# A graph layer and a gated feed-forward layer on one core: full-height edge sums, five scatters per group, and a new order at both starts

## The chip, the cores and the metric

One core of one Trainium2 chip runs the kernel. The metric is the device time of one execution in microseconds (us). The time before is the median of three runs.

## The reference

`x` is 50000 x 256 in float32, with 50000 edges (`src`, `dst`, sorted by `dst` as drawn). The first layer is a graph layer, the second a gated feed-forward layer; both add to `x` and both start with a layer norm.

```python
xn = layernorm(x)
agg = segment_sum(xn[dst], src, num_segments=N)        # edge_index = stack([src, dst])
cnt = segment_sum(ones, src, num_segments=N)
x = x + xn @ W1.T + b1 + (agg / max(cnt, 1)) @ W2.T + b2
xn = layernorm(x)
shared = mlp(xn, sW1, sb1, sW2, sb2, sW3, sb3)         # 256 -> 256 -> 128 -> 256, relu
experts = 4 x mlp(xn, eW1, eb1, eW2, eb2, eW3, eb3)    # 256 -> 128 -> 64 -> 256, relu
gates = softmax(xn @ gW + gb); w = softmax(top2(gates))
x = x + shared + sum of the 2 chosen experts * w
```

## The kernel before

The rows are cut into 100 groups of 500 (`NG`, `GN`); in a group, row `4p + s` sits on partition `p` (125 of them) in sub-block `s` (4 of them). Products are done in split float32: each operand as a high part (`_hi`) and the rest (`_lo`), three products for two. Each engine runs a program of its own, in the order written; semaphores tie them together. DMAs are issued by SP (loads), ACT (stores of y and z) and POOL (indirect ones). The program has two stages with a barrier between them.

**First stage** (the first block; its loop runs `g` over the 100 groups on every engine). It makes `y = xn W1 + bias` and `z = xn W2` of each group and stores both in device memory, and it sorts the edges into a table.

- SP (L297 to L362): loads of the edges, x, the weights, then per group `load_x(g + 6)`; ten DMAs of 400 KB that fill the table with an empty value (`NFILL`, two in each of the first five groups); the feed-forward weights at `g` = 20 and constants at `g` = 24.
- DVE: `stats(m)` gives mean and variance of groups 2m and 2m + 1 (`a_var`), `neg_bias(m)` needs the result of POOL's `rstd(m)`, `low(g)` makes `xT_lo`, `count_chunk(k)` numbers the edges by running counts (5 chunks in 4 groups), `slots(b)` turns them into places in the table for 20 scatters.
- POOL (L365 to L413): `rstd(m)` (L374), and 400 indirect DMAs `scatter(e)` (L386), which write 125 edges each. From group `G_SCAT` = 8 it issues 4.5 scatters per group, three of them ahead of the group's `rstd` (every second group has one, `rstd(g // 2 + 2)`), so that the last is in group 96. After them come the table's loads, `edges_onehots` of group 0, and `gather` of group 0, which needs every z in memory.
- ACT: `norm(g)` (needs `neg_bias`), the high parts, the evictions `half_rows`, the stores.
- PE: `transposes(g + 1)`, then `rows_of(g, s)`: 13 matmuls each (L721: the bias, a product of `two_ones` with `bias_r`, whose rows 0 and 32 hold the high and the low part; L725), and `gather_counts`. At the start stand 16 transposes of the edge arrays (L752), then `transposes(0)`.

In DVE's code of the first stage `stats(0)` (L570) stands ahead of the work on `dst`, the bias and the weights' low part (L571 to L590), then come `stats(1)`, `low(0)`, and `neg_bias(1)` (L601).

**Second stage** (`step_tensor` and the like; one step per group, of which three groups are in work at a time). For group `g` POOL gathers the rows of z named in the table (5 chunks of 128 edges, L165), makes their one-hot matrices (`e_oh`, L177); PE sums them into the four sub-blocks by matmul; DVE adds y and x and makes the statistics; POOL makes `l2_rstd` (L1502); then the feed-forward layer follows. In the table, chunks 0, 1 and half of chunk 2 hold the edges of sub-blocks 0 and 1, the rest those of sub-blocks 2 and 3 (`WINDOW`). So `sum_edges` takes chunks 0, 1 or 3, 4 for a sub-block, and `sum_middle` takes chunk 2: two matmuls of 64 rows side by side, one on partitions 0 to 63 for sub-block `a`, one on 64 to 127 for sub-block `2 + a`. In `step_pool` the order is gather of `i + 4`, one-hots of `i + 3`, `l2_rstd` of `i + 2`; in step -2 the gather comes last.

Of the kernel before, what the change touches and what calls it, by code (L numbers as in the profile page):

```python
# [12 lines left out]
P = 128  # L13
# [45 lines left out]
NSC = 8  # L59
WINDOW = ((0, 2), (0, 2), (0, NS), (2, NS), (2, NS))  # L60


def build(nc, x, src, dst, w1t, w2t, b12, wl1, bl1, wl2, bl2, wl3, b3, gw, gb,
          ident, iota, codes, selg, tie, out, y_d, z_d, code_d, tab_d, tabx_d,
          agg_x, cnt_x):
    with ExitStack() as ctx:
# [114 lines left out]
        with ExitStack() as c1:  # L181
# [11 lines left out]
            with ExitStack() as c0:  # L193
# [13 lines left out]
                st_bh = sb("st_bh", [1, D], F32R, c0)  # L207
                b3_hi = sb("b3_hi", [NB3, D], F32R, c0)
# [43 lines left out]
                s_bs = sem("bias_ready")  # L252
                s_fillset = sem("fill_set")
# [42 lines left out]
                with nc.Block() as block:  # L296
                    @block.sync  # L297
                    def _(sp):
                        def load_x(g):
                            if g >= XB:  # L300
                                sp.wait_ge(a_xn, NS * (g - XB) + NS)
                            for r in SPLIT:
                                sp.dma_start(xs[r, g % XB], x_v[g][r]).then_inc(s_x[g % XB], 16)

                        def load_codes(m):
                            if m >= 2:
                                sp.wait_ge(s_soh, 2 * CB4 * (m - 1))
                            row = code_d[CB4 * m:CB4 * (m + 1)].rearrange("k c -> (k c)")
                            sp.dma_start(codes_b[:, m % 2], row.partition_broadcast(NG))\
                              .then_inc(s_bc[m % 2], 16)  # L310

                        sp.dma_start(ei[:, 0], src).then_inc(s_src, 16)
                        load_x(0)
                        load_x(1)
                        sp.dma_start(st_w12[:, :, 0:D], w1t).then_inc(s_w12, 16)
                        sp.dma_start(st_w12[:, :, D:2 * D], w2t).then_inc(s_w12, 16)
                        sp.dma_start(st_b[:], b12.partition_broadcast(1)).then_inc(s_w12, 16)
                        sp.dma_start(ei[:, 1], dst).then_inc(s_dst, 16)
                        sp.dma_start(ident_sb[:], ident).then_inc(s_id, 16)
                        sp.dma_start(code2[:], codes).then_inc(s_c2, 16)  # L320
                        load_x(2)
                        load_x(3)
                        sp.wait_ge(s_code, 1)
                        sp.dma_start(code_d, code16[:]).then_inc(s_codest, 16)
                        load_x(4)
                        load_x(5)
                        sp.wait_ge(s_codest, 16)
                        load_codes(0)
                        load_codes(1)
                        blocks = 2  # L330
                        for g in range(NG):
                            if g + XB < NG:
                                load_x(g + XB)
                            if g == 0:
                                sp.wait_ge(s_fillset, 3)
                            if 2 * g < NFILL:
                                for k in (2 * g, 2 * g + 1):
                                    sp.dma_start(fill_v[0][:, k * FILL:(k + 1) * FILL], fill[:])\
                                      .then_inc(s_filled, 16)
                            if g == 20:  # L340
                                sp.dma_start(st_wl1[:], wl1).then_inc(s_wl, 16)
                                sp.dma_start(st_wl2[:], wl2).then_inc(s_wl, 16)
                                sp.dma_start(st_wl3[:], wl3).then_inc(s_wl, 16)
                            if g == 24:
                                sp.dma_start(st_gw[:], gw).then_inc(s_wl, 16)
                                sp.dma_start(st_b3[:], b3).then_inc(s_wl, 16)
                                sp.dma_start(st_sel[:], selg).then_inc(s_wl, 16)
                                sp.dma_start(iota_sb[:], iota).then_inc(s_cst, 16)
                                sp.dma_start(bl1_sb[:], bl1).then_inc(s_cst, 16)
                                sp.dma_start(bl2_sb[:], bl2).then_inc(s_cst, 16)  # L350
                                sp.dma_start(gb_sb[:], gb.partition_broadcast(P)).then_inc(s_cst, 16)
                                sp.dma_start(tie_sb[:], tie).then_inc(s_cst, 16)
# [12 lines left out]
                    def _(pool):  # L365
# [28 lines left out]
                        for g in range(NG):  # L394
                            if g >= G_SCAT:
                                n = min(EC, (g - G_SCAT) * 9 // 2)
                                m = min(EC, (g + 1 - G_SCAT) * 9 // 2)
                                for e in range(n, min(n + 3, m)):
                                    scatter(e)
                            if g % 2 == 0 and g + 4 < NG:  # L400
                                rstd(g // 2 + 2)
                            if g >= G_SCAT:
                                for e in range(n + 3, m):
                                    scatter(e)
# [11 lines left out]
                    def _(dve):  # L416
# [89 lines left out]
                        def low_weights(n):  # L506
# [27 lines left out]
                            elif n == 4:  # L534
# [14 lines left out]
                        dve.memset(two_ones[:].bitcast(F32), 1.0).then_inc(s_bs, 1)  # L549
# [20 lines left out]
                        stats(0)  # L570
# [8 lines left out]
                        neg_bias(0)  # L579
                        dve.wait_ge(s_w12, 16 * 3)  # L580
                        dve.tensor_tensor(st_bs[:], st_b[:, 0], st_b[:, 1], ALU.add).then_inc(s_bs, 1)
                        dve.wait_ge(s_bs, 4)
                        dve.tensor_copy(st_bh[:], st_bs[:]).then_inc(s_bs, 1)
                        dve.wait_ge(s_bs, 5)
                        dve.tensor_tensor(bias_r[32:33], st_bs[:], st_bh[:].bitcast(F32),
# [4 lines left out]
                                          ALU.subtract).then_inc(s_wlo, 1)  # L590
                        stats(1)
                        low(0)
# [8 lines left out]
                        neg_bias(1)  # L601
# [96 lines left out]
                    def _(pe):  # L698
# [46 lines left out]
                        pe.wait_ge(s_id, 16)  # L745
                        for a in range(4):
# [9 lines left out]
                        transposes(0)  # L756
                        pe.wait_ge(s_whi, 1)
                        pe.wait_ge(s_wlo, 1)
                        pe.wait_ge(s_bs, 7)
# [284 lines left out]
        with ExitStack() as c2:  # L1044
# [39 lines left out]
            def step_tensor(pe, i):  # L1084
# [18 lines left out]
                def sum_edges(k):  # L1103
                    s = S_ORDER[k]
                    cols_ = slice(s * SP_, (s + 1) * SP_)
                    for q in ((0, 1), (3, 4))[s // 2]:
                        pe.matmul(bank[2 + s][0:SP_, 0:DX], e_oh[:, q, cols_], e_hi[:, q, :],  # L1107
                                  start=q in (0, 3), stop=False)
                        pe.matmul(bank[2 + s][0:SP_, 0:D], e_oh[:, q, cols_], e_lo[:, q, :],  # L1109
                                  start=False, stop=False)  # L1110

                def sum_middle():
                    for a in range(2):
                        for part in range(2):
                            for s, r in ((a, slice(0, P // 2)), (2 + a, slice(P // 2, P))):
                                cols_ = slice(s * SP_, (s + 1) * SP_)
                                if part == 0:
                                    pe.matmul(bank[2 + s][0:SP_, 0:DX], e_oh[r, 2, cols_],  # L1118
                                              e_hi[r, 2, :], start=False, stop=False)
                                else:  # L1120
                                    pe.matmul(bank[2 + s][0:SP_, 0:D], e_oh[r, 2, cols_],  # L1121
                                              e_lo[r, 2, :], start=False,
                                              stop=True).then_inc(S["agg_done"], 1)
# [52 lines left out]
                if front:  # L1176
                    sum_edges(2)
                    sum_edges(3)
                    sum_middle()
# [312 lines left out]
            def step_pool(pool, i):  # L1492
                if (i + 4).exists() and i.c != -2:
# [10 lines left out]
                if i.c == -2:  # L1504
                    gather(pool, i + 4)
# [144 lines left out]
```

## Time and profile before

| | |
|---|---|
| median of 3 runs | 3192.42 us (3191.91 to 3192.6) |
| the profiled execution | 3191.91 us, its span 3190.4 us |
| PE busy | 3083.1 us, 97% of the span |
| PE weight loads busy | 2792.0 us, 88% |
| DVE busy | 2675.3 us, 84% |
| ACT busy | 1941.6 us, 61% |
| POOL busy | 1852.6 us, 58% |
| granted clock of TensorE, mean | 0.987 |

The first stage ends on PE at about 851 us, the second starts on it at about 870 us. Busy shares are means over two stages that have little in common, so each stage is to be read by itself. POOL's issuing time between two indirect DMAs (about 0.3 us) is not counted as busy.

### The profile page before, as it was taken

The numbers are of one execution on the slowest core, as the hardware profiler recorded it, in microseconds if no ns is written. First come the engines' busy times: TensorE is split into PE (matmuls) and PEld (weight loads), VectorE is DVE, ScalarE is ACT, GpSimd is POOL, SyncE is SP. The second block draws the span as 40 slices with busy tenths as digits, with TensorE's granted clock in tenths as the row PEclk, the third lists the DMA queues.
The fourth block names the chain that finished last, engine by engine and source line by source line (L and its number), as shares of the span: only waits on it lengthen the run. The fifth ranks groups of instructions, "written<-read, shape, count | busy, mean of one in ns | idle before, by whom it ended". The sixth has DMA issues, their size and how long they took to land.

```text
span 3190.4 us, 61476 instructions
## 1 busy us (share of the span) xinstructions
PE 3083.1 (97%) x20817; PEld 2792.0 (88%) x20817; DVE 2675.3 (84%) x7211; ACT 1941.6 (61%) x3507; POOL 1852.6 (58%) x1554
## 2 busy tenths in 40 slices
PE   7999999999789999999999999999999999999998
PEld 7999999999678888888888888888888888888887
DVE  8988888885288888888888888888888888888886
ACT  5655555656455656565656566666666666666665
POOL 1788888888665555555555555555555555555540
PEclk9999999999899999999999999999999999999999
DMA  7777677777533333333333333333333333333320
GB/s 244 222 218 204 198 204 199 201 194 205 151 103 100 87 98 88 97 89 94 92 93 92 92 91 90 94 89 97 86 99 85 100 86 101 85 100 86 98 79 27
DMA packets 201824, 387.38 MB, mean 121 GB/s; under 512 B 106671, under 2 KB 109821, under 8 KB 201506
## 3 DMA queue, kind: packets, MB, share of 16 engines
q1 hardware_dynamic: 133906, 226.02, 26.2%
q10 hardware_dynamic: 30800, 102.42, 10.0%
q0 software_dynamic: 36800, 54.95, 7.4%
q8 instruction: 168, 2.75, 0.4%
q14 instruction: 150, 1.23, 0.1%
HBM read 236.11 MB, written 161.00 MB: 124 GB/s over the span
## 4 chain that ended last, share of the span: by engine, by line
PE 71%; POOL 1%; DVE 1%; issue 0%; ACT 0%; DVEq 0%; POOLq 0%
PE acc L1138 25%; PE acc L1200 13%; PE acc L1097 12%; PE acc L1186 3%; PE acc L1107 3%; PE acc L1109 3%; PE acc L1162 3%; PE acc L1196 2%; PE acc L1154 1%; PE acc L1211 1%; PE acc L1118 1%; PE acc L1148 1%; PE acc L1121 1%; POOL e_oh L177 0%; POOL rows L165 0%
## 5 line engine op out<-in xcount | busy, mean ns | idle before, releaser
L165 POOL DMA_INDIRECT rows<-z_d,tab x500 | 571.2, 1142 | 616.2 <-DMA tab<-tab_d 476.6
L177 POOL TENSOR_SCALAR e_oh<-iota_sb,tab 128x250 fp32r<-128x250 f32 (+1 forms) x500 | 541.1, 1093 | 448.3 <-PE acc L1121 442.5
L1138 PE MATMUL acc<-x1T_hi,wl_hl 128*128 128x500 f32 x2400 | 665.1, 392 | 0.0
L386 POOL DMA_INDIRECT tab_d<-pair,idx x400 | 551.4, 1378 | 118.5 <-issue 111.1
L725 PE MATMUL acc<-w_hl,xT_hi 128*125 128x256 f32 x3200 | 574.9, 285 | 0.1
L1138 PEld LDWEIGHTS acc<-x1T_hi,wl_hl 128*128 128x128 f32 x2400 | 443.6, 188 | 83.7
L1200 PE MATMUL acc<-wl_hl,h_hi 128*125 128x256 f32 x2400 | 479.3, 282 | 0.0
L725 PEld LDWEIGHTS acc<-w_hl,xT_hi 128*125 128x125 f32 x3200 | 470.6, 190 | 0.3
L1401 DVE TENSOR_TENSOR h_lo<-h1f,h_hi 128x500 fp32r<-128x500 f32 x600 | 397.3, 676 | 47.2 <-ACT h_hi L1238 38.4
L1231 ACT ACTIVATE h1f<-acc,bl_sb 128x500 f32<-128x500 f32 x600 | 403.9, 673 | 14.2
L1200 PEld LDWEIGHTS acc<-wl_hl,h_hi 128*125 128x125 f32 x2400 | 392.2, 186 | 3.9
L1097 PE MATMUL acc<-h_hi,wl_hl 128*128 128x500 f32 x1200 | 384.6, 401 | 0.6 <-DVE h_lo L1401 0.5
L1238 ACT CAST h_hi<-h1f 128x500 fp32r<-128x500 f32 x600 | 365.7, 609 | 15.9
L1138 PE MATMUL acc<-x1T_lo,wl_hl 128*128 128x500 f32 x1200 | 368.2, 388 | 0.0
L1200 PE MATMUL acc<-wl_hl,h_lo 128*125 128x256 f32 x1200 | 336.9, 281 | 0.0
L725 PE MATMUL acc<-w_hl,xT_lo 128*125 128x256 f32 x1600 | 325.3, 285 | 0.1
L1258 ACT ACTIVATE ga<-z 125x16 f32<-125x16 f32 x100 | 21.6, 216 | 445.1 <-DVE z L1308 445.1
L1413 DVE TENSOR_TENSOR h_lo<-h2f,h_hi 128x500 fp32r<-128x500 f32 x300 | 203.1, 677 | 85.6 <-ACT h_hi L1254 81.6
L1138 PEld LDWEIGHTS acc<-x1T_lo,wl_hl 128*128 128x128 f32 x1200 | 226.3, 189 | 45.8
L725 PEld LDWEIGHTS acc<-w_hl,xT_lo 128*125 128x125 f32 x1600 | 249.7, 190 | 0.4 <-issue 0.2
L1097 PEld LDWEIGHTS acc<-h_hi,wl_hl 128*128 128x128 f32 x1200 | 211.1, 189 | 34.7 <-DVE h_lo L1401 1.3
L479 DVE TENSOR_TENSOR_SCAN cnt<-oh,cnt,zeros 100x500 f16<-100x500 f16 x198 | 237.8, 1242 | 0.0
(148 smaller groups left out, 6399.4 us busy)
## 6 DMA issues: line engine op xcount, KB each, us to landing
xs<-in_x SPq DMA_DIRECT2D x100, 448.0 KB
z_d<-zs ACTq DMA_DIRECT2D x100, 448.0 KB
y_d<-ys ACTq DMA_DIRECT2D x100, 448.0 KB
y_sb<-y_d SPq DMA_DIRECT2D x100, 448.0 KB
x_sb<-in_x SPq DMA_DIRECT2D x100, 448.0 KB
out<-x_sb SPq DMA_DIRECT2D x100, 448.0 KB
codes_b<-code_d SPq DMA_DIRECT2D x25, 390.6 KB
rows<-z_d,tab POOLq DMA_INDIRECT x500
```

The costliest lines, as they stand in the source:

```text
L165: pool.indirect_dma_start(out=rows[g.h][:, q, :], out_offset=None, in_=z_d, in_offset=bass.IndirectOffsetOnAxis(ap=tab[g.h][:, q, 0:1], ax ...
L177: pool.tensor_scalar(e_oh[:, q, w], iota_sb[:, w], tab[g.h][:, q, 1:2].bitcast(F32), None, ALU.is_equal).then_inc(S["e_oh_ready"], 1)
L386: pool.indirect_dma_start(out=tab_d, out_offset=bass.IndirectOffsetOnAxis(ap=idx[:, n:n + 1], axis=0), in_=pair[:, 2 * n:2 * n + ROW], in_ ...
L479: dve.tensor_tensor_scan(cnt16[:, k % 2, h, :], oh16[:, h, :], zeros16[:], before, ALU.add, ALU.add).then_inc(s_sv, 1)
L725: mm = pe.matmul(o, (xT_hi, xT_lo)[a][:, g % 2, f, cols_], w12_hl[:, w, f, wt], start=b == 4 and n == 0, stop=n == 5)
L1097: mm = pe.matmul(bank[t % 2][:, 0:GN], wl2_hl[:, w, 2 * t + e, :], (h1_hi, h1_lo)[a][:, 2 * t + e, :], start=n == 0, stop=n == 5)
L1138: mm = pe.matmul(bank[L1_BANKS[t]][:, 0:GN], wl1_hl[:, w, f, t * P:(t + 1) * P], (x1T_hi, x1T_lo)[a][:, f, :], start=n == 0, stop=n == 5)
L1200: mm = pe.matmul(o, (h2_hi, h2_lo)[a][:, t, cols_], wl3_hl[:, w, t, :], start=False, stop=n == 3 * H2T - 1)
L1231: act.activation(h1f[t % NF1][:], bank[L1_BANKS[t]][:, 0:GN], ACT.Relu, bias=bl1_sb[:, t:t + 1]).then_inc(S["h1_relu_ready"], 1)
L1238: act.copy(h1_hi[:, t, :], h1f[t % NF1][:]).then_inc(S["h1_hi_ready"], 1)
L1401: dve.tensor_tensor(h1_lo[:, t, :], h1f[t % NF1][:], h1_hi[:, t, :].bitcast(F32), ALU.subtract).then_inc(S["h1_lo_ready"], 1)
L1413: dve.tensor_tensor(h2_lo[:, t, :], h2f[t][:], h2_hi[:, t, :].bitcast(F32), ALU.subtract).then_inc(S["h2_lo_ready"], 1)
```

## The change

Five edits. (1) In the sums over edges the half-height pairs are gone; each sub-block takes three full chunks (0, 1, 2 or 2, 3, 4), so 24 full-height matmuls stand for 16 full-height ones and 8 of half height. (2) POOL issues 5 scatters per group in the place of 4.5, two of them ahead of `rstd`. (3) In `step_pool` the gather comes first in step -2 too. (4) At the start, DVE does `stats(0)` behind the work on `dst`, bias and weights, `neg_bias` right behind its `stats`; PE does `transposes(0)` ahead of the 16 transposes of the edge arrays; the low part of the bias is made in a row of its own and moved to row 1 of `bias_r` by a DMA, on which PE waits ahead of its loop. (5) SP loads `codes` and the identity earlier, and issues all ten fills, the bias's row, the feed-forward weights and the constants in one run ahead of its loop.

```diff
+PER_G = 5
@@ SP
 sp.dma_start(ei[:, 0], src).then_inc(s_src, 16)
+sp.dma_start(code2[:], codes).then_inc(s_c2, 16)
 load_x(0)
 load_x(1)
 ...
 sp.dma_start(st_b[:], b12.partition_broadcast(1)).then_inc(s_w12, 16)
+sp.dma_start(ident_sb[:], ident).then_inc(s_id, 16)
 sp.dma_start(ei[:, 1], dst).then_inc(s_dst, 16)
-sp.dma_start(ident_sb[:], ident).then_inc(s_id, 16)
-sp.dma_start(code2[:], codes).then_inc(s_c2, 16)
 ...
 load_codes(0)
 load_codes(1)
+sp.wait_ge(s_fillset, 3)
+for k in range(NFILL):
+    sp.dma_start(fill_v[0][:, k * FILL:(k + 1) * FILL], fill[:]).then_inc(s_filled, 16)
+sp.wait_ge(s_bs, 7)
+sp.dma_start(bias_r[1:2].bitcast(F32), st_bl[:].bitcast(F32)).then_inc(s_row, 16)
+sp.dma_start(st_wl1[:], wl1).then_inc(s_wl, 16)
 ...
+sp.dma_start(tie_sb[:], tie).then_inc(s_cst, 16)
 blocks = 2
 for g in range(NG):
     if g + XB < NG:
         load_x(g + XB)
-    if g == 0:
-        sp.wait_ge(s_fillset, 3)
-    if 2 * g < NFILL:
-        for k in (2 * g, 2 * g + 1):
-            sp.dma_start(fill_v[0][:, k * FILL:(k + 1) * FILL], fill[:])\
-              .then_inc(s_filled, 16)
-    if g == 20:
 ...
@@ POOL
 if g >= G_SCAT:
-    n = min(EC, (g - G_SCAT) * 9 // 2)
-    m = min(EC, (g + 1 - G_SCAT) * 9 // 2)
-    for e in range(n, min(n + 3, m)):
+    n = (g - G_SCAT) * PER_G
+    for e in range(n, min(n + 2, EC)):
         scatter(e)
 if g % 2 == 0 and g + 4 < NG:
     rstd(g // 2 + 2)
 if g >= G_SCAT:
-    for e in range(n + 3, m):
+    for e in range(n + 2, min(n + PER_G, EC)):
         scatter(e)
@@ DVE
-dve.memset(two_ones[:].bitcast(F32), 1.0).then_inc(s_bs, 1)
+dve.memset(two_ones[:].bitcast(F32), 0.0).then_inc(s_bs, 1)
 ...
-stats(0)
 dve.wait_ge(s_dst, 16)
 ...
-neg_bias(0)
 dve.wait_ge(s_w12, 16 * 3)
 dve.tensor_tensor(st_bs[:], st_b[:, 0], st_b[:, 1], ALU.add).then_inc(s_bs, 1)
 dve.wait_ge(s_bs, 4)
+dve.memset(two_ones[0:2].bitcast(F32), 1.0).then_inc(s_bs, 1)
 dve.tensor_copy(st_bh[:], st_bs[:]).then_inc(s_bs, 1)
-dve.wait_ge(s_bs, 5)
-dve.tensor_tensor(bias_r[32:33], st_bs[:], st_bh[:].bitcast(F32),
+dve.wait_ge(s_bs, 6)
+dve.tensor_tensor(st_bl[:], st_bs[:], st_bh[:].bitcast(F32),
                   ALU.subtract).then_inc(s_bs, 1)
 ...
 dve.tensor_tensor(w12_hl[:, 1], st_w12[:], w12_hl[:, 0].bitcast(F32),
                   ALU.subtract).then_inc(s_wlo, 1)
+stats(0)
+neg_bias(0)
 stats(1)
+neg_bias(1)
 low(0)
 ...
-neg_bias(1)
 dve.wait_ge(s_c2, 16)
@@ PE
 pe.wait_ge(s_id, 16)
+transposes(0)
 for a in range(4):
 ...
-transposes(0)
 pe.wait_ge(s_whi, 1)
 pe.wait_ge(s_wlo, 1)
-pe.wait_ge(s_bs, 7)
+pe.wait_ge(s_bs, 8)
+pe.wait_ge(s_row, 16)
@@ second stage, step_tensor
-    for q in ((0, 1), (3, 4))[s // 2]:
+    chunks = [q for q in range(EQ) if WINDOW[q][0] <= s < WINDOW[q][1]]
+    for q in chunks:
         pe.matmul(bank[2 + s][0:SP_, 0:DX], e_oh[:, q, cols_], e_hi[:, q, :],
-                  start=q in (0, 3), stop=False)
-        pe.matmul(bank[2 + s][0:SP_, 0:D], e_oh[:, q, cols_], e_lo[:, q, :],
-                  start=False, stop=False)
-
-def sum_middle():
 ...
+                  start=q == chunks[0], stop=False)
+        mm = pe.matmul(bank[2 + s][0:SP_, 0:D], e_oh[:, q, cols_], e_lo[:, q, :],
+                       start=False, stop=q == chunks[-1])
+    mm.then_inc(S["agg_done"], 1)
 ...
     sum_edges(3)
-    sum_middle()
@@ second stage, step_pool
-if (i + 4).exists() and i.c != -2:
+if (i + 4).exists():
     gather(pool, i + 4)
 ...
-if i.c == -2:
-    gather(pool, i + 4)
```

## Rows read from the trace of the kernel before

**Rows 1.** The stretches of two stages: us, then busy us (x instructions) of PE, PEld, DVE, ACT, POOL, clock, DMA.

```profile
112.16:821.33 709.17, 661.51 (x5768) 654.48 (x5767) 580.05 (x1522) 428.70 (x846) 596.20 (x421) 0.97 0.73 201
920.00:3160.00 2240.00, 2238.83 (x13691) 1965.44 (x13689) 1940.77 (x5271) 1398.30 (x2447) 1159.51 (x1052) 1.00 0.33 90
```

**Rows 2.** The waits of the whole execution: us in total, times, longest.

```profile
POOL a_rstd L374 <- DVE a_var L442: 80.0, 7, 18.5
...
DVE a_nb L450 <- POOL a_rstd L374: 64.5, 37, 3.8
```

**Rows 3.** POOL in order of time, first stage and its end.

```profile
112.16 2.71 POOL L374 TENSOR_TENSOR a_rstd<-a_var,half_neg 125x8 f32<-125x8 f32 x1
...
775.92 1.68 POOL L374 TENSOR_TENSOR a_rstd<-a_var,half_neg 125x8 f32<-125x8 f32 x1
...
821.33 1.67 POOL L374 TENSOR_TENSOR a_rstd<-a_var,half_neg 125x8 f32<-125x8 f32 x1
823.23 1.25 POOL L386 DMA_INDIRECT tab_d<-pair,idx  x1 [0.24 <-issue]
...
836.73 1.19 POOL L386 DMA_INDIRECT tab_d<-pair,idx  x1 [0.30 <-issue]
...
855.76 1.14 POOL L165 DMA_INDIRECT rows<-z_d,tab  x1 [7.00 <-DMA z_d<-zs]
```

**Rows 4.** PE in order of time, from the first stage to the second.

```profile
850.68 0.40 PE L725 MATMUL acc<-w_hl,xT_hi 128*125 128x256 f32 x2
...
869.84 0.55 PE L1107 MATMUL acc<-e_hi,e_oh 128*125 128x258 f32 x1 [18.67 <-DVE e_lo L1343]
```

**Rows 5.** The steady state of the second stage on PE, one pass in order of time.

```profile
1162.92 0.28 PE L1107 MATMUL acc<-e_hi,e_oh 128*125 128x258 f32 x1
1163.04 0.28 PE L1109 MATMUL acc<-e_lo,e_oh 128*125 128x256 f32 x1
1163.25 0.39 PE L1118 MATMUL acc<-e_hi,e_oh 64*125 64x258 f32 x2
...
1163.92 0.72 PE L1186 MATMUL acc<-x1T_hi,gw_hl 128*128 128x500 f32 x2
```

**Rows 6.** The second stage's start, all engines in order of time.

```profile
874.88 5.59 POOL L177 TENSOR_SCALAR e_oh<-iota_sb,tab 128x250 fp32r<-128x250 f32 x5 [0.53 <-PE acc L1121]
...
880.45 1.04 POOL L1502 TENSOR_TENSOR l_rstd<-l_var,half_neg 125x4 f32<-125x4 f32 x1
...
881.69 1.15 POOL L165 DMA_INDIRECT rows<-z_d,tab  x1 [0.20 <-issue]
...
883.19 1.38 DVE L1432 TENSOR_SCALAR x1n_sb<-x_sb,l_mv,l_rstd 125x256 f32<-125x256 f32 x4
```

**Rows 7.** The first 24 us, all engines in order of time.

```profile
8.99 2.70 DVE L430 BATCH_NORM_STATS2 a_st<-xs 125x6 f32<-125x256 f32 x8
...
10.33 1.04 ACT L666 CAST w_hl<-st_w 128x1024 fp32r<-128x1024 f32 x1 [8.08 <-DMA st_b<-in_b]
...
12.27 0.17 DVE L442 TENSOR_SCALAR a_var<-a_mv 125x8 f32<-125x8 f32 x1
...
12.91 4.00 PE L752 MATMUL acc<-ident_sb,flat 100*125 100x100 f32 x16 [12.91 <-DVE flat L572]
...
16.26 1.20 DVE L589 TENSOR_TENSOR w_hl<-st_w,w_hl 128x1024 fp32r<-128x1024 f32 x1
16.40 0.67 SPq L309 DMA_DIRECT2D codes_b<-code_d  x2
...
17.10 1.93 PE L705 MATMUL acc<-ident_sb,xn 125*128 125x125 f32 x8 [0.19 <-ACT xn L640]
...
23.70 0.56 PE L721 MATMUL acc<-bias_r,two_ones 128*125 128x256 f32 x1
```

**Rows 8.** The ten fill DMAs, time from issue to landing.

```profile
DMA to landing us min/median/max: 4.4/7.9/9.9
```

**Rows 9.** One stretch of the start; columns as in rows 1, last the GB/s.

```profile
24.00:28.00 4.00, 4.00 (x28) 4.00 (x27) 3.92 (x12) 2.55 (x5) 0.00 (x0) 1.00 1.03 362
```

More of the change, by code:

```diff
@@ L207, in build @@
                 st_bh = sb("st_bh", [1, D], F32R, c0)
+                st_bl = sb("st_bl", [1, D], F32R, c0)
                 b3_hi = sb("b3_hi", [NB3, D], F32R, c0)
@@ L252, in build @@
                 s_bs = sem("bias_ready")
+                s_row = sem("bias_row_moved")
                 s_fillset = sem("fill_set")
@@ L329, in _ @@
                         load_codes(1)
+                        sp.wait_ge(s_fillset, 3)
+                        for k in range(NFILL):
+                            sp.dma_start(fill_v[0][:, k * FILL:(k + 1) * FILL], fill[:])\
+                              .then_inc(s_filled, 16)
+                        sp.wait_ge(s_bs, 7)
+                        sp.dma_start(bias_r[1:2].bitcast(F32), st_bl[:].bitcast(F32)).then_inc(s_row, 16)
+                        sp.dma_start(st_wl1[:], wl1).then_inc(s_wl, 16)
+                        sp.dma_start(st_wl2[:], wl2).then_inc(s_wl, 16)
+                        sp.dma_start(st_wl3[:], wl3).then_inc(s_wl, 16)
+                        sp.dma_start(st_gw[:], gw).then_inc(s_wl, 16)
+                        sp.dma_start(st_b3[:], b3).then_inc(s_wl, 16)
+                        sp.dma_start(st_sel[:], selg).then_inc(s_wl, 16)
+                        sp.dma_start(iota_sb[:], iota).then_inc(s_cst, 16)
+                        sp.dma_start(bl1_sb[:], bl1).then_inc(s_cst, 16)
+                        sp.dma_start(bl2_sb[:], bl2).then_inc(s_cst, 16)
+                        sp.dma_start(gb_sb[:], gb.partition_broadcast(P)).then_inc(s_cst, 16)
+                        sp.dma_start(tie_sb[:], tie).then_inc(s_cst, 16)
                         blocks = 2
@@ L333, in _ @@
                                 load_x(g + XB)
-                            if g == 0:
-                                sp.wait_ge(s_fillset, 3)
-                            if 2 * g < NFILL:
-                                for k in (2 * g, 2 * g + 1):
-                                    sp.dma_start(fill_v[0][:, k * FILL:(k + 1) * FILL], fill[:])\
-                                      .then_inc(s_filled, 16)
-                            if g == 20:
[L341 to L352, printed above, removed]
                             if blocks < NCH // CB4 and CB4 * (blocks - 1) <= last_chunk(g) + 1:
@@ L1105, in sum_edges @@
                     cols_ = slice(s * SP_, (s + 1) * SP_)
-                    for q in ((0, 1), (3, 4))[s // 2]:
+                    chunks = [q for q in range(EQ) if WINDOW[q][0] <= s < WINDOW[q][1]]
+                    for q in chunks:
                         pe.matmul(bank[2 + s][0:SP_, 0:DX], e_oh[:, q, cols_], e_hi[:, q, :],
-                                  start=q in (0, 3), stop=False)
-                        pe.matmul(bank[2 + s][0:SP_, 0:D], e_oh[:, q, cols_], e_lo[:, q, :],
-                                  start=False, stop=False)
-                def sum_middle():
[L1113 to L1123, printed above, removed]
+                                  start=q == chunks[0], stop=False)
+                        mm = pe.matmul(bank[2 + s][0:SP_, 0:D], e_oh[:, q, cols_], e_lo[:, q, :],
+                                       start=False, stop=q == chunks[-1])
+                    mm.then_inc(S["agg_done"], 1)
                 if back:
```

## The prediction, written before the changed kernel was run

> **What bounds the kernel now.** I read the busy shares by stage first, then the waits, then each engine in order of time around the places that the diff touches. A mean over the span says "PE 97%", but the stages differ [rows 1]. In the second, PE is busy 2238.8 of 2240 us, so each us added to or taken from PE's stream there counts in full, 100 times over. In the stretch of the first stage between two `rstd` (112.16 to 821.33 us) PE is busy 661.5 of 709.2 us, and something else sets the pace.
>
> That something is POOL. It waited for the variance that `rstd` needs 80.0 us in all but in 7 waits only, and these lie ahead of the scatters; DVE waited for POOL's `a_rstd` 37 times, 64.5 us [rows 2]. From 112.16 us to the last scatter's end at 837.92 POOL does nothing but scatters and `rstd`, one behind the other [rows 3]. Its busy 596 of 709 us [rows 1] hides this, as 0.30 us of issue between two scatters is not counted. Between the two `rstd` stand 42 pairs of groups: 42 x 9 = 378 scatters and 42 `rstd`. An `rstd` with its issue takes 1.90 us (821.33 to 823.23), so a scatter takes (709.17 - 42 x 1.90) / 378 = 1.665 us, a pair of groups 16.9 us. Late in the stage the scatter itself is 1.19 + 0.30 = 1.49 us and the pair (821.33 - 775.92) / 3 = 15.1 us [rows 3]; earlier something on DVE or in the queues stretches it.
>
> The last scatter is not what the second stage waits for: it ends at 837.9, PE's last row product at about 851, and POOL's first gather starts at 855.76, released by the store of z [rows 3, 4]. PE then starts the second stage at 869.84.
>
> **The change, part by part.** Sum against the profiled execution's own 3191.91 us (span 3190.4 and 1.5 around it); the median of the runs is 0.5 above it.
>
> *Edge sums, +19 us.* A full-height matmul takes one slot of 0.12 us (1162.92 to 1163.04). The last full one starts at 1163.04 and so gives way at 1163.16; the next work after the eight half-height ones starts at 1163.92 [rows 5]. They cost 0.76 us: four slots for four pairs (0.48), and about 0.28 for changing height and back (the first pair starts 0.09 late, for one). In their place come 8 full slots, 0.95 to 0.96 us. Difference 0.19 us, times 100 groups. DVE's weight is unchanged, and nothing hides it, as PE never rests. Bounds: 0.16 (slots at 0.115) to 0.28 us (if the bubble ahead of L1186 stays), so 16 to 28 us. The Trainium skill (TensorEngine Tiling (Array Packing), Overview) puts row tiling at "Up to 2×": by that the pairs would take half of 0.95 us and the edit would cost 47 us; the trace has 0.76, since the change of height is in it, and the trace decides.
>
> *Five scatters per group, +55 us.* The work of POOL does not shrink; it is packed into 80 groups in the place of 89. `rstd(7)` (group 10) is the first that POOL gives without a pause. From the one before it POOL now has 10 scatters and not 9 to do: 112.16 + 1.7 = 113.8. From there to `rstd(46)` in group 88, the first behind which no scatters stand, are 388 scatters and 39 `rstd`: 388 x 1.665 + 39 x 1.90 = 720 us, so it starts at 834. In the kernel before `rstd(46)` starts at 775.92 [rows 3], 58 us sooner. Behind it the new kernel is freer: PE's 60 matmuls a group at 0.12 us make 7.1 to 7.2, against 7.57 us (half of 15.1) under scatters. Before, PE ended 851 - 821.3 = 29.7 us after `rstd(49)` [rows 3, 4]; for `rstd(46)`, with six groups more, 29.7 + 6 x 7.2 = 73 against the 75 that the trace has. Net 58 - 2 = 56; if the stretching of scatters (64 us in all over the 709) belongs to DVE's work, which stays the same, and not to each scatter, it is 54. I take 55. PE has room for that: a pair asks 10 x 1.665 + 1.9 = 18.6 us of POOL and at most 661.5 / 42 = 15.7 of PE [rows 1]. The early end of the scatters brings nothing at the handover, where z's store is last. That `rstd` stands behind two scatters and not three, and that scatters would wait for `slots`, cost nothing: `slots(b)` is made two groups ahead, and POOL is the late one. Bounds 45 to 65, the upper one if the clock's dips (below) reach the path.
>
> *The start, +12 us.* DVE reaches `stats(0)` at 8.99 and ends its variance at 12.44; the chain behind it, to 17.46 (5.0 us), now goes ahead of it. That chain needs `dst`, which had landed by 12.44, and as it was issued just behind the bias that released ACT at 10.33, hardly before 10.5 [rows 7]. So `stats(0)` ends at 19 to 21 and not at 12.4, and with it `rstd`, `norm`, `transposes(0)` (17.10): 24 to 25.5. Then PE still has the 16 transposes, which now run in one block ahead of `transposes(1)` (4.0 us before, partly waiting), and 2 us of `transposes(1)`: first row product at about 32, not 23.70: +8. But PE now waits for the bias's row too, and that DMA stands behind all ten fills. The codes are issued at 16.40 (free to go once `code16` is stored), the fills from 17.1. In the trace such a small transfer takes its turn: the bias, 2 KB, issued behind x of two groups and the weights, released ACT only at 10.33 [rows 7]. From 16.40 the queue owes x of groups 4 and 5 and the codes (1.8 MB by their shapes) and then the fills (4.1 MB); a stretch with fills in it moved 362 GB/s [rows 9], so 5 and 11.3 us, to 32.7, with the way to memory about 34, then `transposes(1)`: 36. That is +12. Bounds: +7 (row early, DVE's chain done at 15.6) and +17 (three quarters of that rate). The fills spread out took 7.9 us each to land [rows 8], which shows the queue standing. The Trainium skill (DMA: Bandwidth & Descriptors, Queues, rings and completion order) says that completion is "not FIFO per issuing engine"; a row that overtakes the fills would make this +8 and not +12, but the same section lets a semaphore rise only after the earlier writes of its own DMA engine. The shift is not swallowed later: everything up to the first scatter is paced by DVE and PE. The early weights and constants (2 MB by their shapes) stand ahead of `load_x(6)` and end at about 40 us, x of group 6 by 45 (an estimate by the same rate, with the stores beside it); `stats(3)`, three groups of 7 us behind the first row product, asks for it at about 56. The `two_ones` edit changes contents alone.
>
> *Gather first in step -2, +4 us.* Before, POOL did the one-hots at 874.88, `l2_rstd` at 880.45, then the gather (five at 1.3 us, 6.5) [rows 6]. Now the gather stands ahead of both: one-hots at 881.2, `l2_rstd` ends at 887.7 and not at 881.5. DVE, busy with `e_lo` till then, made x1n at 883.19, so PE's first transposes slip by 4.5 us. The rows of group 2 come 6.5 us sooner and nobody asks for them. Nothing in front of PE is ahead enough to swallow it; bounds 0 and +6.2.
>
> *No cost:* the constants that moved from groups 20 and 24 lie beside a stretch that POOL holds.
>
> Sum: 19 + 55 + 12 + 4 = 90 us. 3191.9 + 90 = 3282 us.
>
> **Rivals.**
> - *POOL is late, not full (faster).* What DVE waits for could be the place of `rstd` behind three scatters; it is now behind two, so each pair gains up to 1.67 us, 42 x 1.67, at most the 64.5 us that DVE waits in all [rows 2], and packing costs nothing. Then 3192 - 64 + 35 = 3163. It decides once it gives back over 35 us. Against it: POOL has no gap in which to be early [rows 3]. 2%.
> - *Scatters get cheaper when others are slowed.* If a scatter falls halfway to 1.49 us, 388 x 0.087 = 34 us come back: 3248. The stretched ones come while DVE counts, and the counting remains. 10%.
> - *TensorE's clock goes into the path.* The granted clock is 0.97 in the long stretch [rows 1], at 2.4 GHz so it spends a small part at 1.2 GHz. PE will now stand 18.6 - 15.7 = 2.9 us per pair, over twice as long as now (1.2). The lower level must cost over 2.9 us a pair to show; at 4 us it adds 39 x 1.1 = 43 us: 3325. 10%.
> - *The sums are not dearer* (the change of height costs nothing that the full slots don't): 3263, 4%.
> - *The row overtakes the fills:* 3278; inside my range.
>
> **How the numbers follow.** My sum 74%, of which its own range is 3262 to 3300 (bounds of all four terms do not fall together). The 8 in 10 range leaves out the first rival and half of the third, and takes in the second: 3243 to 3312. Changes within 0.2% (6.4 us) are what a measurement can't tell from none. Slower: 0.97; same: 0.01; faster: 0.02.
>
> **What would show it.** In the changed trace: from 125 us on pairs of `rstd` 18.5 us apart, to about 845; scatters over there, and PE at 7.2 us per group afterwards; PE's last row product at about 918; first row product at 36 us, released by a DMA; 24 sum matmuls in 2.9 us in the second stage where now 2.7 are used, a pass longer by 0.19 us; x1n of group 0 about 4.5 us later after PE's start. I am wrong if the `rstd` spacing stays at 17 us, if POOL shows waits for the variance in the middle of the stage, or if PE's clock in it falls much below 0.9.

## The result, and where the time went

The changed kernel takes 3266.89 us (median of 4 runs, 3265.14 to 3270.93) against 3192.16 us (3188.20 to 3192.60, 4 runs) for the kernel before: 1.0239 times as long, 95% interval 1.0221 to 1.0256. The forecast was 3282 us, with 3243 to 3312 as the range. The profiled execution took 3267.08 us, its span 3265.5; the span of the profile before was 3190.4, so 75.1 us have to be found.

I followed them along PE and POOL. Line numbers of the changed kernel differ a little: `rstd` is L375, the scatters are L387, the gathers L166, the one-hots L178, the row products L722 and L726, the full-height sums L1110 and L1112. First the two stages, in the columns of [rows 1]:

```profile
126.51:846.16 719.65, 643.64 (x5399) 638.30 (x5399) 557.15 (x1450) 400.05 (x785) 603.36 (x428) 0.92 0.68 185
1000.00:3200.00 2200.00, 2200.00 (x13448) 1960.48 (x13448) 1909.58 (x5191) 1374.08 (x2404) 1138.85 (x1051) 1.00 0.34 92
```

PE, full in the second stage as before, now rests 76 of 720 us in the first, where it rested 48 of 709 [rows 1]. The waits say for whom (us in total, times, longest):

```profile
DVE a_nb L450 <- POOL a_rstd L375: 141.0, 42, 7.6
...
POOL a_rstd L375 <- DVE a_var L442: 125.7, 10, 20.9
```

DVE's wait for POOL has doubled [rows 2]. POOL's own three added waits for the variance are no sign of room in the middle. They stand behind the last scatter, as POOL in order of time shows:

```profile
107.67 1.70 POOL L375 TENSOR_TENSOR a_rstd<-a_var,half_neg 125x8 f32<-125x8 f32 x1 [11.88 <-DVE a_var L442]
...
126.51 1.70 POOL L375 TENSOR_TENSOR a_rstd<-a_var,half_neg 125x8 f32<-125x8 f32 x1
...
846.16 1.67 POOL L375 TENSOR_TENSOR a_rstd<-a_var,half_neg 125x8 f32<-125x8 f32 x1
854.60 1.64 POOL L375 TENSOR_TENSOR a_rstd<-a_var,half_neg 125x8 f32<-125x8 f32 x1 [6.77 <-DVE a_var L442]
869.47 1.64 POOL L375 TENSOR_TENSOR a_rstd<-a_var,half_neg 125x8 f32<-125x8 f32 x1 [13.23 <-DVE a_var L442]
883.12 1.64 POOL L375 TENSOR_TENSOR a_rstd<-a_var,half_neg 125x8 f32<-125x8 f32 x1 [12.00 <-DVE a_var L442]
888.39 5.08 POOL L178 TENSOR_SCALAR e_oh<-iota_sb,tab 128x250 fp32r<-128x250 f32 x5 [3.64 <-DMA tab<-tab_d]
920.63 1.17 POOL L166 DMA_INDIRECT rows<-z_d,tab  x1 [27.15 <-DMA z_d<-zs]
```

`rstd(7)` to `rstd(46)` take 719.65 us, 18.45 a pair of groups. The three behind it follow after 8.4, 14.9 and 13.7 us, at DVE's and PE's pace, and POOL is idle 27 us before its first gather, which waits for z as it did before [rows 3]. PE at the handover:

```profile
915.54 0.40 PE L726 MATMUL acc<-w_hl,xT_hi 128*125 128x256 f32 x2
...
934.68 0.55 PE L1110 MATMUL acc<-e_hi,e_oh 128*125 128x258 f32 x1 [18.64 <-DVE e_lo L1333]
```

So the second stage starts 934.68 - 869.84 = 64.8 us later than in [rows 4]. Of that, 107.67 - 95.48 = 12.2 us are there already at `rstd(6)`, which has only the first two scatters ahead of it (three in the kernel before):

```profile
95.48 1.70 POOL L374 TENSOR_TENSOR a_rstd<-a_var,half_neg 125x8 f32<-125x8 f32 x1 [10.38 <-DVE a_var L442]
```

The other 52.6 us are the packing. This split is good to some 3 us: in the eight traces of this document whose start is that of the kernel before, `rstd(6)` begins between 95.48 and 98.91, at 97.0 on average. The remaining 75.1 - 64.8 = 10.3 us fall between the stage's first sums and its first long run of layer 1. In the chain of work that ended last, that run is in the kernel before

```profile
918.55 8.15 PE acc L1138 x36
```

and in the changed one

```profile
993.65 8.16 PE acc L1129 x36
```

so the way to it takes 59.0 us (from 934.68) where it took 48.7 (from 869.84). Next to nothing is left for the sums. One row of a pass, layer 3's first matmul, gives the pass in the steady stage, here for the kernel before:

```profile
1256.48 0.28 PE L1196 MATMUL acc<-b_r,wT_r 128*125 128x256 f32 x1
...
3018.93 0.28 PE L1196 MATMUL acc<-b_r,wT_r 128*125 128x256 f32 x1
```

and for the changed one:

```profile
1263.12 0.29 PE L1186 MATMUL acc<-b_r,wT_r 128*125 128x256 f32 x1
...
3026.45 0.29 PE L1186 MATMUL acc<-b_r,wT_r 128*125 128x256 f32 x1
```

Both pairs are 77 passes apart: 22.889 and 22.900 us a pass, 0.01 us for 0.19 forecast.

### The profile page after: what moved, and what is told of

It reads as the page before. It is cut to its first block, busy times and chain, and to the rows that moved or that the text cites. A ratio compares the mean times of both kernels' runs of the same rounds, so it can differ in the third digit from the quotient of the medians.

```text
span 3265.5 us, 61478 instructions
## 1 busy us (share of the span) xinstructions
PE 3104.3 (95%) x20817; PEld 2846.7 (87%) x20817; DVE 2673.0 (82%) x7212; ACT 1944.1 (60%) x3507; POOL 1831.9 (56%) x1554
## 4 chain that ended last, share of the span: by engine, by line
PE 70%; DVE 0%; ACT 0%; DMA 0%; POOL 0%; issue 0%; SPq 0%; POOLq 0%; DVEq 0%
PE acc L1129 25%; PE acc L1190 13%; PE acc L1099 12%; PE acc L1110 4%; PE acc L1112 4%; PE acc L1176 3%; PE acc L1153 3%; PE acc L1186 1%; PE acc L1145 1%; PE acc L1201 1%; PE acc L1139 1%; DMA tab<-tab_d 0%; POOL e_oh L178 0%; POOL rows L166 0%; ACT h2f L1234 0%
## 5 line engine op out<-in xcount | busy, mean ns | idle before, releaser
L166 POOL DMA_INDIRECT rows<-z_d,tab x500 | 568.1, 1136 | 645.2 <-DMA tab<-tab_d 486.0
L178 POOL TENSOR_SCALAR e_oh<-iota_sb,tab 128x250 fp32r<-128x250 f32 (+1 forms) x500 | 522.6, 1056 | 470.2 <-PE acc L1112 466.5
L387 POOL DMA_INDIRECT tab_d<-pair,idx x400 | 555.0, 1387 | 118.9 <-issue 104.7
L726 PE MATMUL acc<-w_hl,xT_hi 128*125 128x256 f32 x3200 | 586.6, 289 | 0.0
L726 PEld LDWEIGHTS acc<-w_hl,xT_hi 128*125 128x125 f32 x3200 | 483.2, 195 | 0.0
L1228 ACT CAST h_hi<-h1f 128x500 fp32r<-128x500 f32 x600 | 365.6, 609 | 15.9
L726 PE MATMUL acc<-w_hl,xT_lo 128*125 128x256 f32 x1600 | 331.2, 290 | 0.0
L1110 PE MATMUL acc<-e_hi,e_oh 128*125 128x258 f32 x1200 | 293.0, 283 | 18.6 <-DVE e_lo L1333 18.6
L1112 PE MATMUL acc<-e_lo,e_oh 128*125 128x256 f32 x1200 | 292.3, 283 | 0.0
L726 PEld LDWEIGHTS acc<-w_hl,xT_lo 128*125 128x125 f32 x1600 | 256.3, 195 | 0.0
```

Source lines behind the costliest of these rows:

```text
L166: pool.indirect_dma_start(out=rows[g.h][:, q, :], out_offset=None, in_=z_d, in_offset=bass.IndirectOffsetOnAxis(ap=tab[g.h][:, q, 0:1], ax ...
L178: pool.tensor_scalar(e_oh[:, q, w], iota_sb[:, w], tab[g.h][:, q, 1:2].bitcast(F32), None, ALU.is_equal).then_inc(S["e_oh_ready"], 1)
L387: pool.indirect_dma_start(out=tab_d, out_offset=bass.IndirectOffsetOnAxis(ap=idx[:, n:n + 1], axis=0), in_=pair[:, 2 * n:2 * n + ROW], in_ ...
L726: mm = pe.matmul(o, (xT_hi, xT_lo)[a][:, g % 2, f, cols_], w12_hl[:, w, f, wt], start=b == 4 and n == 0, stop=n == 5)
L1112: mm = pe.matmul(bank[2 + s][0:SP_, 0:D], e_oh[:, q, cols_], e_lo[:, q, :], start=False, stop=q == chunks[-1])
L1228: act.copy(h1_hi[:, t, :], h1f[t % NF1][:]).then_inc(S["h1_hi_ready"], 1)
```

## The experiments

The first four kernels do one part of the change each, on one chip with 22 runs of the kernel before (median 3193.21 us).

**The scatters alone.**

```diff
-n = min(EC, (g - G_SCAT) * 9 // 2)
-m = min(EC, (g + 1 - G_SCAT) * 9 // 2)
-for e in range(n, min(n + 3, m)):
+n = (g - G_SCAT) * PER_G
+for e in range(n, min(n + 2, EC)):
     scatter(e)
 ...
-for e in range(n + 3, m):
+for e in range(n + 2, min(n + PER_G, EC)):
     scatter(e)
```

> Only the five scatters per group, two of them ahead of rstd. Theory (POOL is full from the first scatters to the last): pairs of rstd about 18.6 us apart in place of 16.9 up to group 88, rstd of pair 46 near 833 us in place of 776, PE's row products end 53 to 55 us later, 3245 to 3247 us. Rival (POOL is late, not full, and the place of rstd behind three scatters is what costs): faster, 3128 to 3192 us.

Measured: 3243.11 us, ratio 1.0155 (1.0139 to 1.0170), so 50 us, the larger part of the whole. The edit does two things, the packing and the place of `rstd` behind two scatters in the place of three; they were not run apart. That the time rose rules out the place as what costs.

**The sums alone.** `sum_edges` over all of a group's chunks at full height, no `sum_middle`.

> Only the edge sums of the change (three full-height chunks per sub-block). Theory of the prediction: eight half-height matmuls took 0.76 us and eight full ones take 0.95, so a pass of the second stage is 0.19 us longer, 3211 us in all. Theory after the comparison of the two traces: what leads into and out of the half-height pairs cost more than I counted (a bubble inside the sums and a slower first matmul behind them), so a pass is longer by 0.01 to 0.02 us, 3193 to 3194 us. Rival: the passes were kept at 22.9 us by another engine in both kernels; then the sums alone also change nothing, but PE would show idle time in a pass.

Measured: 3192.72 us, ratio 0.9999 (0.9990 to 1.0008). The edit costs nothing that can be measured. Its own trace has 22.90 us a pass too (77 passes from 1263.47 to 3026.74), which bears out the pass above.

**The start alone.** The order of SP's, DVE's and PE's work in the first 35 us and the bias's row by its own DMA.

> Only the edits of the start (order on DVE, PE and SP, the bias's row moved by a DMA, fills and weights in one run). Theory: the first row product at 37 to 38 us in place of 23.7, the pass through the first stage unchanged behind it, +12 to +14 us, 3204 to 3206 us. Rival (the shift is taken up again before the scatters begin, or the fills issued at once help the queue later): less than +6 us.

Measured: 3204.36 us, ratio 1.0033 (1.0021 to 1.0045): 11 us.

**The gather alone.**

```diff
-if (i + 4).exists() and i.c != -2:
+if (i + 4).exists():
     gather(pool, i + 4)
 ...
-if i.c == -2:
-    gather(pool, i + 4)
```

> Only the gather put first in step -2. Theory of the prediction: one-hots and l2_rstd wait for the 6.5 us of the gather, +4 us, 3196 us. Theory after the traces: the gather also waits for the table of group 2, which is issued behind the y and x loads of two groups and lands some 10 us after its issue, so x1n of group 0 comes about 12 us later and the whole is +10 us, 3202 us.

Measured: 3201.41 us, ratio 1.0023 (1.0014 to 1.0032): 8 us, twice the term. The four parts sum to 50 + 0 + 11 + 8 = 69 us where the whole has 75; the intervals, 3 to 5 us to either side on each, hold the difference.

Four more kernels went for the insides of these parts, again on one chip (before: 3190.87 us, 22 runs).

**Two changes of height instead of one.** The half-height matmuls stay, but in two blocks of four, one behind `sum_edges(2)` and one behind `sum_edges(3)`; the work is the same.

```diff
 sum_edges(2)
+sum_middle(0)
 sum_edges(3)
-sum_middle()
+sum_middle(1)
```

> The kernel before with its half-height pairs in two lots: those of sub-blocks 0 and 2 between the third and the fourth sub-block's full-height ones, those of 1 and 3 at the end. Same matmuls, one more change of height and back per pass. Theory (a change there and back costs about 0.3 us of PE's time, some of it in the matmul behind it): pass 0.25 to 0.35 us longer, 3217 to 3228 us. Rival (the change of height is covered, and the pass was equal for another reason): pass within 0.05 us, 3193 to 3198 us.

Measured: 3232.09 us, ratio 1.0126 (1.0110 to 1.0141), 41 us for 100 changes more, a little above what I expected. From the sums of one pass on PE, in the columns of [rows 5]:

```profile
1167.34 0.34 PE L1107 MATMUL acc<-e_hi,e_oh 128*125 128x258 f32 x1
1167.52 0.28 PE L1109 MATMUL acc<-e_lo,e_oh 128*125 128x256 f32 x1
...
1167.76 0.28 PE L1109 MATMUL acc<-e_lo,e_oh 128*125 128x256 f32 x1
1167.97 0.39 PE L1118 MATMUL acc<-e_hi,e_oh 64*125 64x258 f32 x2
1168.19 0.28 PE L1121 MATMUL acc<-e_lo,e_oh 64*125 64x256 f32 x2
1168.40 0.39 PE L1107 MATMUL acc<-e_hi,e_oh 128*125 128x258 f32 x1
1168.62 0.28 PE L1109 MATMUL acc<-e_lo,e_oh 128*125 128x256 f32 x1
```

Each switch costs twice: the first matmul of the new height (1167.97) starts 0.21 us behind the last (0.12 is a slot), and the next another 0.22 behind that. There and back is 0.09 + 0.10 + 0.09 + 0.10 = 0.38 us, and the measured pass is 23.28 us, 0.39 over the kernel before. The Trainium skill (TensorEngine Tiling (Array Packing), Key Properties) says that changing the tiling mode drains the TensorE; the trace agrees, and shows that the price does not end with the first matmul behind the switch.

**The start without the row's DMA.** As the start alone, but the low half of the bias stays where the kernel before has it, and PE waits for no row.

```diff
-pe.wait_ge(s_bs, 8)
-pe.wait_ge(s_row, 16)
+pe.wait_ge(s_bs, 7)
```

> The start edits, but the bias's low part made in place in row 32 as before, with no DMA of a row and no wait for it. Theory (DVE's order costs 8 us by itself, the row behind the fills the other 5 to 6): first row product at 31 to 33 us, 3200 us. Rival (the row's wait is the whole cost of the start): first row product near 24 us, 3193 us. Second rival (what costs is the run of fills in front of everything, row or not): 3204 us.

Measured: 3196.08 us, ratio 1.0017 (1.0008 to 1.0026): 5 us, so the row costs the other 6 (each time is known to 3 or 4 us). In the start alone PE has

```profile
26.02 1.90 PE L707 MATMUL acc<-ident_sb,xn 125*128 125x125 f32 x8 [26.02 <-ACT xn L642]
27.29 1.01 SPq L338 DMA_DIRECT2D bias_r<-st_bl  x1
27.71 3.53 PE L755 MATMUL acc<-ident_sb,flat 100*125 100x100 f32 x16
...
36.35 1.90 PE L707 MATMUL acc<-ident_sb,xn 125*128 125x125 f32 x8 [5.12 <-issue]
37.91 0.56 PE L723 MATMUL acc<-bias_r,two_ones 128*125 128x256 f32 x1
```

and without the row

```profile
25.71 1.90 PE L704 MATMUL acc<-ident_sb,xn 125*128 125x125 f32 x8 [25.71 <-ACT xn L639]
...
27.40 2.78 PE L752 MATMUL acc<-ident_sb,flat 100*125 100x100 f32 x16
...
30.44 1.05 PE L704 MATMUL acc<-ident_sb,xn 125*128 125x125 f32 x8 [0.26 <-ACT xn L639]
31.25 0.36 PE L720 MATMUL acc<-bias_r,two_ones 128*125 128x256 f32 x1
```

The 5 us of rest ahead of `transposes(1)` carry the label "issue", not a DMA. The label is a guess of the profile's, and the experiment corrects it: take the row away and the rest is gone. From its issue at 27.29 the row of 1 KB took 9 us to release PE. It was issued that late because SP issues its DMAs in order, and the ten fills ahead of the row took SP 8.8 us (18.46 to 27.24).

**The gather alone, its table loaded sooner.** In the step where SP fetches y and x of the first two groups, the table of group 2 goes ahead of those of the second.

```diff
+load_table(e, G(0, 2))
 load_y(e, G(0, 1))
-load_table(e, G(0, 2))
```

> The gather first in step -2, and SP's load of the table of group 2 ahead of the y and x loads of group 1 in place of behind them. Theory (5 to 6 of the 10 us are the table's late landing): the gather starts without the 8 us wait, the one-hots of group 1 some 4 to 6 us sooner than in the kernel with the gather alone, 3196 to 3199 us. Rival (the place of the gather is all): 3201 to 3202 us as with the gather alone.

Measured: 3195.49 us, ratio 1.0013 (1.0004 to 1.0022): 5 us where the gather alone has 8. POOL in the gather alone:

```profile
883.96 1.00 POOL L165 DMA_INDIRECT rows<-z_d,tab  x1 [8.06 <-DMA tab<-tab_d]
...
890.57 5.08 POOL L177 TENSOR_SCALAR e_oh<-iota_sb,tab 128x250 fp32r<-128x250 f32 x5
895.62 1.04 POOL L1502 TENSOR_TENSOR l_rstd<-l_var,half_neg 125x4 f32<-125x4 f32 x1
```

and with the table sooner:

```profile
881.71 6.25 POOL L177 TENSOR_SCALAR e_oh<-iota_sb,tab 128x250 fp32r<-128x250 f32 x5
887.93 1.04 POOL L1502 TENSOR_TENSOR l_rstd<-l_var,half_neg 125x4 f32<-125x4 f32 x1
```

From the stage's first sums to its first long run of layer 1 there are 59.6 us (871.39 to 931.02) in the first and 53.7 (868.95 to 922.66) in the second, against 48.7 in the kernel before: 10.9 us more, and 5.0 more. The wait of POOL's first gather for the table is 8.06 us in the first and still 1.92 in the second (at 875.38), and these 6.1 us are the difference between the two. The five gathers, 6.5 us of POOL in both, and the 1.9 us of wait make 8.4, of which 5.0 reach PE. The intervals of the two times overlap, so it is the traces that settle this.

**Packed the other way.** The scatters begin one group sooner and are spread thinner.

```diff
-G_SCAT = 8
+G_SCAT = 7
-(g - G_SCAT) * 9 // 2
+(g - G_SCAT) * 22 // 5
```

> The kernel before with scatters from group 7 on, 4.4 per group, so that POOL works in the gap in which it waited before group 8 and leaves more of them for the end. Theory (POOL sets the pace while it is full, so what it does earlier or later than the full stretch comes off): 9 scatters fewer between rstd of pair 6 and of pair 49, 10 to 15 us faster, 3178 to 3183 us. Rival (PE is as full as POOL, there is nothing to gain below 16.9 us per pair): 3190 to 3194 us.

Measured: 3181.28 us, ratio 0.9969 (0.9956 to 0.9981), 10 us less than before. The gap of 10.38 us in which POOL waited for the variance ahead of 95.48 now holds four more scatters, and the `rstd` behind them still starts at 95.94:

```profile
92.67 1.19 POOL L386 DMA_INDIRECT tab_d<-pair,idx  x1 [0.30 <-issue]
95.94 1.70 POOL L374 TENSOR_TENSOR a_rstd<-a_var,half_neg 125x8 f32<-125x8 f32 x1 [2.08 <-DVE a_var L442]
```

So far it was open whether five scatters a group cost POOL's time or their traffic in memory. Two kernels tell these apart, both built on the scatters alone (before on their chip: 3190.89 us). Both leave a fifth of the edges out of the table, so their output is not the layer's.

**A fifth of the scatters left out.**

```diff
 def scatter(n):
     ...
+    if n % 5 == 4:
+        return
```

> The scatters alone at five a group (3243 us as a pair of its own), but every fifth scatter is left out, so 320 of 400 edge columns are written and the table lacks a fifth of its edges. If POOL's turn of scatters sets the pace of the first stage, each pair of groups is two scatters shorter: 18.5 - 2 x 1.5 = 15.5 us between one rstd and the next, over some 39 pairs about 117 us off: 3126 us, and TensorE's own 14.4 us a pair is all but the limit. If something else of the pack sets it (TensorE or the x loads), the pair stays over 17 us and the time over 3190.

Measured: 3138.47 us, ratio 0.9837 (0.9820 to 0.9853), 12 us above the 3126 expected. From `rstd(7)` to `rstd(46)` there is one in 15.6 us (111.61 to 720.38, 39 pairs), against 18.4 with the scatters alone, and the window 112 to 700 us has PE full:

```profile
112.00:700.00 588.00, 581.12 (x5240) 575.09 (x5240) 542.54 (x1400) 380.85 (x753) 495.38 (x341) 1.00 0.78 221
```

POOL is no less full in this window: 495.4 us busy, and 87.7 of issue between scatters. The two engines now need the same time.

**A power in place of each scatter left out.**

```diff
     if n % 5 == 4:
+        pool.tensor_tensor(spare[:, ...], spare[:, ...], half_neg[0:SP_, :], ALU.pow)
         return
```

> As the run with every fifth scatter left out, but where one is left out POOL computes a 125x8 power into a spare tile (1.7 us in the rows of rstd, and the issue behind it). If what costs is POOL's own time, the pair of groups is again two steps of about 1.9 us longer: 15.5 + 3.8 = 19.3 us, and the time 3243 + 39 x 0.8 = about 3275 us. If what costs is the scatters' traffic (their 4 x 100 row writes on the DMA rings against loads and stores), it stays with the run that has a fifth fewer of them: about 3126 us.

Measured: 3260.32 us, ratio 1.0223 (1.0206 to 1.0240). The same traffic as the last kernel, and 122 us more. Against the kernel before on its own chip it is 69 us slower, where all 400 scatters are 50 slower. The traces have 39 pairs of 18.84 us against 18.43, 16 us or 0.2 for each of the 80 powers. The cost is POOL's time, not the traffic. I had expected 3275, with pairs of 19.3 us. POOL's groups between 112 and 700 us (busy, mean ns):

```profile
L395 POOL DMA_INDIRECT tab_d<-pair,idx x247 | 359.1, 1454 | 68.6 <-issue 67.2 <-DMA tab_d<-pair,idx 1.4
L389 POOL TENSOR_TENSOR spare<-spare,half_neg 125x8 f32<-125x8 f32 x61 | 106.5, 1746 | 1.5
```

A scatter is 1.45 us busy with 0.28 of issue ahead of it, the power 1.75 with 0.02: the two replace each other nearly one for one.

**The root on ScalarE.** This follows from the last two: give POOL nothing but scatters. In short (the subscripts and the waits are left out):

```diff
-pool.tensor_tensor(a_rstd, a_var, half_neg, ALU.pow)                     # POOL, between scatters
+act.activation(a_sd, a_var, ACT.Sqrt)                  # ACT, behind high(g + 1) of odd g
+dve.reciprocal(a_rstd, a_sd)                           # DVE, ahead of a_nb
-for g in range(NG): ...            # scatters shared out over the groups
+for e in range(EC):
+    scatter(e)
```

> The kernel before, but without POOL's 50 rstd: ScalarE takes a square root of the variance (125x8, some 0.3 us) behind its high parts of odd groups, VectorE a reciprocal (0.2 us and a wait on itself) ahead of a_nb, and POOL has only the 400 scatters, each as soon as its indices are there. If POOL's queue of scatters ahead of rstd is what holds the first stage, no group waits for POOL any more and the stage goes at what TensorE and VectorE need: 15.5 us a pair of groups, as in the run with a fifth fewer scatters, against 17.0, over 42 pairs with some 15 to 20 us more from the groups ahead of the first scatter staying as they are: the time is 3130 to 3145 us. If the scatters' traffic or VectorE were close behind, the pair stays at 16.5 or more and the time at 3170 to 3190. If ScalarE's change of function costs a table load of about 1.3 us twice a pair, ScalarE (429 of 709 us busy before) still has room for it.

Measured: 3155.00 us (3151.68 to 3159.34), ratio 0.9885 (0.9868 to 0.9901) against 3193.21 on its chip: the fastest kernel here that does the whole computation, 38 us under the one before, though 10 above what I expected. The first scatter starts no sooner (83.18, before 80.5), but with no `rstd` among them the scatters also fill the 10.38 us of waiting ahead of 95.48. ScalarE in order of time, with one root in about 16 us and no table load beside it (in the first stage there are two of 1.28 us, at 0.97 and at 12.71 ahead of the first root, and the next comes at 855.69, ahead of the first exponential):

```profile
399.43 0.58 ACT L640 CAST xT_hi<-acc 128x500 fp32r<-128x500 f32 x1
399.89 0.22 ACT L623 ACTIVATE a_sd<-a_var 125x8 f32<-125x8 f32 x1
400.00 2.08 ACT L631 ACTIVATE xn<-xs,a_nb,a_rstd 125x256 f32<-125x256 f32 x4
```

What takes POOL's place is PE with DVE close behind. POOL still issues one scatter behind the other, but nothing waits for them: it is idle 50 us before its first gather at 817.93. The window 200 to 400 us:

```profile
200.00:400.00 200.00, 195.71 (x1774) 193.99 (x1772) 193.23 (x504) 128.56 (x265) 163.13 (x121) 1.00 0.79 220
```

The roots run from 99.84 to 783.00, 43 pairs at 15.9 us where I had said 15.5. 43 x 0.4 = 17 us is the distance to the middle of what I expected.

## Why the prediction was right, and where it was not

- **What bounds the kernel: right, and shown.** POOL's queue sets the first stage: a fifth fewer scatters brought 102 us (the kernel with five a group is 50 above the kernel before on its chip, this one 52 below; I had said 117), and other work of about the same length took them away again. PE bounds the second: 0.39 us more a pass came out as 41 us over 100 passes.
- **Five scatters, 55 us: 52.6 in the trace, 50 by themselves.** `rstd(7)` to `rstd(46)` was worked out as 720 us and took 719.65. `rstd(46)` was forecast for 834 without the start's shift, and came at 846.16 - 12.2 = 834.0, closer than the 3 us above allow one to claim. The early end of the scatters gave nothing back at the handover, as z's store is last there. Of the 58.0 us by which `rstd(46)` was later, the last groups gave 5.4 back, not 3.
- **The start, 12 us: 12.2, partly by luck.** Forecast for the first row product 36, measured 37.62, so 13.9 later than 23.70 [rows 7]. The step "The shift is not swallowed later" did not hold in full. Against the 97.0 above, `rstd(6)` is 10.6 us late and not 13.9 (107.67), in the start alone 11.8 and not 14.2 (108.89), without the row 3.7 and not 7.6 (100.76); the traces do not tell where the rest went. At the first row product the order of work costs these 7.6 us (31.25) and the row 6.7 more (37.91), where I had 8 and 4; in the times it is 5 and 6. The row did not pass the fills: it landed 8.8 us after its issue, where the fills ahead of it took 7.4 (median) and 9.6 at most, so the rival in which it overtakes them is out. I had the row wait behind bytes in the queue; much of its delay was SP, which reached it at 27.29.
- **The gather first, 4 us: 10.3 in the trace, 8 by itself.** The step that failed is "the gather stands ahead of both: one-hots at 881.2". It moved the gather past two operations of POOL, but not past what the gather itself waits for. x1n of group 0 came 12.0 us later after PE's start (960.06 - 934.68, before 883.19 - 869.84), not 4.5. The changed kernel's POOL shows why:

```profile
938.20 1.00 POOL L166 DMA_INDIRECT rows<-z_d,tab  x1 [0.30 <-issue]
947.33 1.00 POOL L166 DMA_INDIRECT rows<-z_d,tab  x1 [8.13 <-DMA tab<-tab_d]
...
953.92 5.08 POOL L178 TENSOR_SCALAR e_oh<-iota_sb,tab 128x250 fp32r<-128x250 f32 x5
958.98 1.04 POOL L1492 TENSOR_TENSOR l_rstd<-l_var,half_neg 125x4 f32<-125x4 f32 x1
```

  SP issued that table at 936.76, behind y and x of two groups. Before, one-hots and `l_rstd` filled that wait; now they stand behind it.
- **The sums, 19 us: 0.** The step that failed is "about 0.28 for changing height and back". I counted the late start of the first half-height pair, the pair behind it and the gap at the end, but stopped at L1186's start. L1186 itself gives way 0.55 us later where its twin in the changed kernel (L1176) takes 0.44:

```profile
1239.20 0.28 PE L1112 MATMUL acc<-e_lo,e_oh 128*125 128x256 f32 x1
1239.32 0.60 PE L1176 MATMUL acc<-x1T_hi,gw_hl 128*128 128x500 f32 x2
1239.76 0.61 PE L1176 MATMUL acc<-x1T_lo,gw_hl 128*128 128x500 f32 x2
```

  In the kernel before, whose L1186 starts at 1163.92 [rows 5], the next is

```profile
1164.47 0.61 PE L1186 MATMUL acc<-x1T_lo,gw_hl 128*128 128x500 f32 x2
```

  That is 0.11 of the 0.19. Another 0.06 was a stall at the ninth sum of the kernel before (1162.14 to 1162.32 where a slot is 0.12; the kernel with two changes of height has it too, at 1167.34), which is gone. Why it is gone was not tried. Together: from a pass's first sum to layer 3's first matmul are 3.74 us in the kernel before (1161.18 to 1164.92) and 3.75 with the sums alone (1164.57 to 1168.32). For this term the rival "The sums are not dearer", at 4%, is what came.
- **The clock.** It fell to 0.92 in the first stage, and PE was busy 643.64 / 39 = 16.5 us a pair and not 15.7. Its rest was 1.95 us a pair where 2.9 were forecast, but the pair was still 18.45 us: the rest covers it, and that rival is out. So are the cheaper scatters, as 719.65 for 720 shows.

The total was 15 us too high: 19 of the sums and 2 of the packing too much, 6 of the gather too little. The sums and the gather both missed their own bounds (16 to 28 us and 0 to 6.2). The time fell within the range because the range was wide enough for the sums' miss, and the gather's took a third of it back, not because each term held.

## What to carry to other kernels

Where an in-order queue of one engine carries both bulk work and a small result that others wait for, the queue's time per turn sets the stage, whatever its busy share says; spread the bulk over every turn there is (10 us here), or move the small result to another engine (38 us here). Before an operation is moved ahead, look at when its own input lands, not only at what it passes. When a tiling mode is weighed against plain matmuls, count the starts up to the second matmul behind the switch, on both sides of it.

## What the runs showed of the hardware

- A change of the matmul's height and back costs 0.38 to 0.39 us beside matmuls of 0.12 us, so four pairs of half-height matmuls (0.48 + 0.39) are hardly cheaper than eight full ones (0.96).
- POOL's issue of one scatter of 125 rows is 1.19 to 2.28 us of its time in the kernel before, 1.67 with the gap on average (what stretches it was not tried), and a fifth fewer of them brought POOL down to PE's pace.
- A DMA of 1 KB behind 4 MB of fills released its reader 9 us after its issue; without it PE went on after 0.26 us.
- ScalarE's square root ran between copies and identities without another table load from the first root (14.01 us) to the end of the first stage, 0.22 us for 125x8.
